# Attention and expert block on one core: one exponential a tile, values loaded whole and split by quarters, keys projected by halves, half-tile release of transposed blocks

## The chip, the core and the metric

The kernel runs on one core of one Trainium2 chip. The metric is the device time of one execution, in microseconds (us). The engines that matter are TensorE (PE in the profile; PEld is its weight load), VectorE (DVE), ScalarE (ACT), GpSimd (POOL) and SyncE (SP), which issues most of the DMAs. Engines run their own instruction streams in order and meet through semaphores.

## The reference, cut to what matters

Only the attention is touched by the change; the mixture of experts behind it is not.

```python
def _L0_gnn_ref(node_matrix, adjacency_matrix, Wks, Wqs, Wvs, Wo):   # node_matrix: layernorm(x), 2048 x 256
    adj = jnp.maximum(adjacency_matrix, jnp.eye(n))
    keys    = jnp.einsum('nj,hjk->hnk', node_matrix, Wks)            # 8 heads, key size 64
    queries = jnp.einsum('nj,hjk->hnk', node_matrix, Wqs)
    values  = jnp.einsum('nj,hjk->hnk', node_matrix, Wvs)
    atts = jnp.einsum('hqk,hmk->hqm', queries, keys) / key_dim ** 0.5
    atts = atts - 1e+16 * (1.0 - adj)[None, :, :]
    atts = jax.nn.softmax(atts, axis=-1)
    return jnp.einsum('hqm,hmk,hko->qo', atts, values, Wo)
x = x + _L0_gnn_ref(_layernorm(x), adj, Wks, Wqs, Wvs, Wo)
x = x + _L0_ffn_ref(_layernorm(x), ...)                              # untouched
```

## The kernel before, in words

A head has 2048 queries and 2048 keys. A step `n` works on a pair of tiles of 128 queries; a head has eight pairs, called c0 to c7 here (`c = n % PAIRS`), and there are 64 steps and three more to empty the pipeline. The steps are written out three times in the program: three ahead of a loop, eight in the loop body (seven rounds of it), the rest behind it. The order inside a step is written by hand, for each engine in its own list: `plan` for PE, `scalar_plan` for ACT, `vector_plan` for DVE. The letters in these lists are the items below.

- S: PE multiplies 128 queries with 1024 keys (four matmuls of 512 columns, L496 and L497) into one of three PSUM slots that are used in turn. DVE adds the mask, writes the scores to `pr` and takes the row maximum (L661); after both halves it makes the bias (`nbias`, L666).
- X: ACT takes the exponential of one half tile in place and sums the row (L566), two for a tile.
- H and L: each half tile of `pr` is split in two 16-bit parts: ACT writes the high one (L577), DVE the low one (L673, which reads `pr` and the high part from SBUF).
- SP then issues a transposing DMA of that half tile into `turned` (L292). It first waits until the values product of two pairs earlier has finished (`s_pv`, L290).
- PV: PE multiplies the values with the transposed weights, 16 key tiles of three matmuls with 256 columns each (L516 to L518). The values `v` are held as three 16-bit parts of 64 columns: the first matmuls take parts one and two together as 128 stationary columns, the third takes part three and 64 columns of zeros.
- E and W: for the pair three steps back ACT copies the product out (L581), DVE makes its low part (L683), PE multiplies with the output weights (L439 to L441, into a slot), ACT scales by the reciprocal row sum (L589), and POOL adds to the result (`xacc`, L412). R on DVE adds the two half sums (L677) and takes the reciprocal (L679).
- K: in c7 PE projects keys and queries of the next head, in two halves of 1024 nodes. ACT and DVE write high and low parts (L554, L555, L644, L647), and POOL issues DMAs that copy the keys to the other 64 partitions (L259).
- The values of the next head come back from DRAM in two halves, both into the same buffer `raw_v`: the first issued in c3, the second in c1 after POOL has begun to split the first one. POOL splits each half with four instructions (L356, L358, L361, L364) in c1 and c2, the first when PE has passed key tile 7 of the last pair of the old head, the second when that pair is finished.

PE waits for both halves of the keys before the first S of a head. The functions that the diff touches follow.

## Time and profile before

| | |
|---|---|
| median of 3 runs | 1231.37 us (1231.29 to 1231.54) |
| the profiled execution's own time | 1231.92 us |
| its span, first to last instruction | 1230.2 us |
| mean granted TensorE clock | 0.911 |
| busy: DVE, PE, ACT, POOL | 987.4, 964.1, 748.9, 313.4 us |
| attention loop, first to last score tile | about 49 to 955 us |
| experts | about 980 to 1230 us |

Busy time is a sum over stages. Read it beside the stretch of one pair or one head, since an engine that is busy 80% of the span can be busy without a gap in most pairs and idle for long in a few. A duration in a row is that of the instruction with its own stalls in it: an instruction that waits for a port looks long, not idle. Matmuls overlap in the pipeline, so what one costs is the distance between two starts, not the duration.

### The profile page before, as it was taken

How to read it: one execution, taken by the hardware profiler on the slowest of the kernel's cores; microseconds unless marked ns; L12 is line 12 of the kernel's file. 1: busy time of each engine (PE TensorE's matmuls, PEld its weight loads, DVE VectorE, ACT ScalarE, POOL GpSimd, SP SyncE). 2: the span in 40 equal slices, each digit the busy share in tenths (PEclk: the TensorE clock that was granted, in tenths of full speed). 3: DMA queues.
4: the chain of work that ended last, by engine and by line, in shares of the span. 5: the costliest groups of instructions: out<-in, count | busy, mean ns of one | idle time of the engine just before them, and what ended most of it. 6: DMA issues, size and time to landing. Idle time of an engine off the chain costs nothing. (4 is left out here: it accounts for less than half of the span.)

```text
span 1230.2 us, 19725 instructions
## 1 busy us (share of the span) xinstructions
PE 964.1 (78%) x5700; PEld 730.4 (59%) x5700; DVE 987.4 (80%) x1769; ACT 748.9 (61%) x1225; POOL 313.4 (25%) x340
## 2 busy tenths in 40 slices
PE   3767887888789877878887898778788585999990
PEld 2645665666567656656665676566566474777760
DVE  7469888898699879888986998698889548888885
ACT  1366777686678667776766787677768331444440
POOL 3120112111311321121113113211311131257761
PEclk8878998999899889989998999899899857999996
DMA  9968997798799879986987998799879599123336
GB/s 151 171 155 146 182 183 149 140 186 156 141 191 177 154 145 188 183 160 136 187 155 142 191 177 156 143 190 182 161 138 184 94 246 333 39 70 103 101 85 222
DMA packets 575787, 196.58 MB, mean 160 GB/s; under 512 B 543296, under 2 KB 566528, under 8 KB 575488
## 3 DMA queue, kind: packets, MB, share of 16 engines
q1 hardware_dynamic: 566784, 171.94, 69.6%
q0 software_dynamic: 8960, 24.13, 9.6%
q8 instruction: 19, 0.31, 0.1%
q14 instruction: 24, 0.20, 0.0%
HBM read 51.32 MB, written 14.68 MB: 54 GB/s over the span
## 5 line engine op out<-in xcount | busy, mean ns | idle before, releaser
L661 DVE CUSTOM_DVE_ANT_0 pr<-slot,mask 128x1024 f32<-128x1024 f32 x256 | 305.5, 1221 | 124.3 <-PE slot L497 100.6
L566 ACT ACTIVATE pr<-pr,nbias 128x1024 f32<-128x1024 f32 x256 | 292.1, 1142 | 131.6 <-DVE nbias L666 120.8
L516 PE MATMUL po<-turned,v 128*128 128x256 f16 x1024 | 290.8, 284 | 72.9 <-POOL v L364 36.6
L673 DVE SCALAR_TENSOR_TENSOR parts<-pr,parts 128x1024 f16<-128x1024 f32 x256 | 306.0, 1237 | 9.0 <-ACT parts L577 8.6
L517 PE MATMUL po<-turned,v 128*128 128x256 f16 x1024 | 288.3, 282 | 0.0
L518 PE MATMUL po<-turned,v 128*128 128x256 f16 x1024 | 287.7, 281 | 0.0
L577 ACT ACTIVATE parts<-pr 128x1024 f16<-128x1024 f32 x256 | 256.5, 1044 | 15.9 <-DMA turned<-parts 15.7
L496 PE MATMUL slot<-kh,q 128*128 128x512 f32 x512 | 231.9, 453 | 28.6 <-DMA kl<-kl 23.0
L497 PE MATMUL slot<-kl,q 128*128 128x512 f32 x512 | 212.0, 414 | 0.0
L516 PEld LDWEIGHTS po<-turned,v 128*128 128x128 bf16 x1024 | 102.7, 100 | 162.9 <-issue 110.2
L412 POOL TENSOR_TENSOR xacc<-xacc,y 128x512 f32<-128x512 f32 x64 | 87.0, 1359 | 420.6 <-ACT y L589 420.5
L496 PEld LDWEIGHTS slot<-kh,q 128*128 128x128 f32 x512 | 103.7, 202 | 47.8 <-issue 28.0
L589 ACT ACTIVATE y<-slot,rinv 128x256 f32<-128x256 f32 x128 | 53.6, 470 | 106.9 <-PE slot L441 106.9
L518 PEld LDWEIGHTS po<-turned,v 128*128 128x128 bf16 x1024 | 103.6, 101 | 15.0
L497 PEld LDWEIGHTS slot<-kl,q 128*128 128x128 f32 x512 | 103.6, 202 | 12.8
L517 PEld LDWEIGHTS po<-turned,v 128*128 128x128 bf16 x1024 | 103.5, 101 | 10.8
L439 PE MATMUL slot<-woh,oh 128*128 128x256 f32 x128 | 42.8, 335 | 84.8 <-DVE ol L683 83.6
L1047 PE MATMUL ps_h<-w,xT 128*128 (+1 forms) x256 | 96.2, 499 | 0.0
L439 PEld LDWEIGHTS slot<-woh,oh 128*128 128x128 f32 x128 | 24.4, 191 | 100.4 <-DVE ol L683 75.6
L1096 ACT ACTIVATE sg<-gg,acts 128x192 f32<-128x192 f32 x64 | 29.1, 455 | 84.0 <-DVE gg L1302 84.0
L1065 PE MATMUL ps_y<-w,teT 96*128 (+1 forms) x256 | 66.2, 381 | 0.0
L677 DVE TENSOR_TENSOR rinv<-rsum 128x2 f32<-128x2 f32 x64 | 59.8, 935 | 0.0
(170 smaller groups left out, 1339.9 us busy)
## 6 DMA issues: line engine op xcount, KB each, us to landing
w<-in_L_ffn_expert_w_dram SPq DMA_DIRECT2D x16, 384.0 KB, 11.0
mask<-in_adj_dram POOLq DMA_DIRECT2D x4, 1024.0 KB, 28.1
v_all<-turned SPq DMA_DIRECT2D x4, 1024.0 KB, 5.3
turned<-parts SPq DMA_TRANSPOSE x256, 4.5
raw_v<-v_all SPq DMA_DIRECT2D x14, 256.0 KB, 2.9
kh<-kh POOLq DMA_DIRECT2D x14, 256.0 KB, 4.1
kl<-kl POOLq DMA_DIRECT2D x14, 256.0 KB, 4.5
w<-in_L_ffn_expert_w_dram SPq DMA_DIRECT2D x16, 192.0 KB, 11.4
```

Source lines behind the costliest of these rows:

```text
L412: pool.tensor_tensor(xt, xt, y[:, :, :], ALU.add).then_inc(s_add, 1)
L439: pe.matmul(o, lh, rh, start=first, stop=False)
L496: pe.matmul(o[:, b * CQ:(b + 1) * CQ], qt, kh[:, cols], start=True, stop=False)
L497: last = pe.matmul(o[:, b * CQ:(b + 1) * CQ], qt, kl[:, cols], start=False, stop=True)
L516: pe.matmul(o, v[:, kt, 0:2 * DK], high, start=(kt == 0), stop=False)
L517: pe.matmul(o, v[:, kt, 0:2 * DK], low, start=False, stop=False)
L518: last = pe.matmul(o, v[:, kt, 2 * DK:4 * DK], high, start=False, stop=(kt == NT - 1))
L566: act.activation(pr[:, i, cols], pr[:, i, cols], ACT.Exp, bias=nbias[:, i:i + 1], scale=EXP_SCALE, accum_out=rsum[:, m % 2, half, j:j + 1] ...
L577: act.activation(parts[:, u % 4, 0, :], pr[:, (2 * m + j) % 4, cols], ACT.Copy, scale=LIFT).then_inc(s_high, 1)
L661: dve.tensor_tensor_reduce(pr[:, i, cols], slots[k % NS][:, :], mask[:, qt, cols], 1.0, -3.0e38, ALU.add, ALU.max, mx[:, i, half:half + 1] ...
L673: dve.scalar_tensor_tensor(parts[:, u % 4, 1, :], pr[:, (2 * m + j) % 4, cols], LIFT, parts[:, u % 4, 0, :], ALU.mult, ALU.subtract).then_ ...
L1047: last = pe.matmul(ps_h[b][:, 0:HID], xT[:, b, j, :], w1[:, e, j, :], start=(j == 0), stop=(j == J - 1))
```

## The change

The edits are these.

- One exponential over the whole tile of 2048 instead of two, and one row sum; so R is the reciprocal alone (it now waits for the exponential itself, with a wait of its own).
- `v` has no zero columns; the third matmul has 64 stationary columns and writes 64 of the 128 output partitions. It stands between the other two.
- `raw_v` holds a whole head; one DMA of 512 KB in c3 loads it. POOL splits it by quarters, all in c1 (and in the 16 instructions that this makes, each of half the size). PE waits for each quarter where it needs it.
- A transposing DMA of the first half waits only for the first half of the product two pairs earlier (`s_pv_half`).
- Keys: PE starts the S of a half when that half is projected and copied. In c7 the projections stand apart, among S and PV; W of c7 goes from the end of the step to its middle; ACT and DVE follow. On POOL the addition goes ahead of the key copies.
- E on DVE goes ahead of the second S of a step; in c0 the first S goes ahead of the eight PV tiles on PE.

```diff
             if last_pair(n):
-                return s[:1] + pv[:2] + s[1:2] + pv[2:4] + s[2:3] + pv[4:6] + s[3:] + pv[6:8] + [("K", 0), ("K", 1)] + pv[8:] + w
+                return s[:1] + pv[:4] + s[1:2] + pv[4:8] + w + s[2:3] + pv[8:12] + [("K", 0)] + s[3:] + pv[12:] + [("K", 1)]
             if n % PAIRS == 0:
-                return pv[:8] + w + s[:1] + pv[8:10] + s[1:2] + pv[10:12] + s[2:3] + pv[12:14] + s[3:] + pv[14:]
+                return s[:1] + pv[:8] + w + s[1:2] + pv[8:12] + s[2:3] + pv[12:] + s[3:]
...
             if last_pair(n):
-                return x_[0] + e + h_[0] + x_[1] + h_[1] + ks + w
+                return x_[0] + e + h_[0] + w + ks[:1] + x_[1] + ks[1:] + h_[1]
...
-            if n % PAIRS == 0:
-                return e + low[0] + r + s + low[1]
-            return s[:2] + e + low[0] + r + s[2:] + low[1] + ks
+            return s[:1] + e + s[1:2] + low[0] + r + s[2:3] + ks[:1] + s[3:] + ks[1:] + low[1]
...
-                    sp.wait_ge(s_pv, p - 1 + off["pair"])
+                    sp.wait_ge((s_pv_half, s_pv)[half], p - 1 + off["pair"])
...
-                        load_v(sp, h + 1 + off["head"], 0)
+                        load_v(sp, h + 1 + off["head"])
...
-                    if c == 1:
-                        sp.wait_ge(s_v, 8 * h + 2 + off["v"])
-                        sp.sem_inc(s_sync_tick)
-                        load_v(sp, h + off["head"], 1)
...
+                def refill(parts_):
+                    if c == 1 and PAIRS <= n < LAST:
+                        for part in parts_:
+                            if part in (0, 2):
+                                pool.wait_ge(s_v_used, 2 * (h - 1) + part // 2 + 1 + off["head2"])
+                            else:
+                                pool.wait_ge((s_pv_half, s_pv)[part // 2], PAIRS * h + off["pair"])
...
+                            split_v(part, raw_v[:, part * QT:(part + 1) * QT, :], 16 * h + 4 * part + off["v"])
...
+                refill((0, 1))
...
+                refill((2, 3))
...
-                            for a in range(2):
-                                k = SLOT[max(n - 1, 0), ("K", a)]
-                                pe.wait_ge(s_free[k % NS], k // NS + 1 + off["buf"])
+                            k = SLOT[max(n - 1, 0), ("K", half)]
+                            pe.wait_ge(s_free[k % NS], k // NS + 1 + off["buf"])
...
+                        if kt % QT == 0 and m % PAIRS == 0:
+                            pe.wait_ge(s_v, 16 * (m // PAIRS) + 4 * (kt // QT + 1) + off["v"])
...
                         pe.matmul(o, v[:, kt, 0:2 * DK], high, start=(kt == 0), stop=False)
-                        pe.matmul(o, v[:, kt, 0:2 * DK], low, start=False, stop=False)
-                        last = pe.matmul(o, v[:, kt, 2 * DK:4 * DK], high, start=False, stop=(kt == NT - 1))
+                        pe.matmul(o[0:DK, :], v[:, kt, 2 * DK:3 * DK], high, start=False, stop=False)
+                        last = pe.matmul(o, v[:, kt, 0:2 * DK], low, start=False, stop=(kt == NT - 1))
...
-                        act.activation(pr[:, i, cols], pr[:, i, cols], ACT.Exp, bias=nbias[:, i:i + 1], scale=EXP_SCALE,
-                                       accum_out=rsum[:, m % 2, half, j:j + 1]).then_inc(s_prob, 1)
+                        act.activation(pr[:, i, :], pr[:, i, :], ACT.Exp, bias=nbias[:, i:i + 1], scale=EXP_SCALE,
+                                       accum_out=rsum[:, m % 2, j:j + 1]).then_inc(s_prob, 1)
...
-                        dve.tensor_tensor(rinv[:, m % 4, :], rsum[:, m % 2, 0, :], rsum[:, m % 2, 1, :], ALU.add).then_inc(s_rsum, 1)
-                        dve.wait_ge(s_rsum, m + 1 + off["pair"])
-                        dve.reciprocal(rinv[:, m % 4, :], rinv[:, m % 4, :]).then_inc(s_rinv, 1)
+                        dve.wait_ge(s_prob, 2 * m + 2 + off["tile"])
+                        dve.reciprocal(rinv[:, m % 4, :], rsum[:, m % 2, :]).then_inc(s_rinv, 1)
```

In a plain step (neither c0 nor c7) this stood on DVE before, from the second S's maximum (`mx`) to the start of the third S; REGISTER_ALU and ISA rows without tiles are waits.

```order
L661 ISA mx 128x1
L665 REGISTER_ALU
L666 TENSOR_SCALAR nbias<-mx 128x1
L683 SCALAR_TENSOR_TENSOR ol<-po,oh 128x256
L672 REGISTER_ALU
L673 SCALAR_TENSOR_TENSOR parts<-pr,parts 128x1024
L672 REGISTER_ALU
L673 SCALAR_TENSOR_TENSOR parts<-pr,parts 128x1024
L677 TENSOR_TENSOR rinv<-rsum 128x2
L678 REGISTER_ALU
L679 RECIPROCAL rinv<-rinv 128x2
```

Now E (`ol`) stands ahead of the second S of the step:

```order
L682 SCALAR_TENSOR_TENSOR ol<-po,oh 128x256
L658 REGISTER_ALU
L661 ISA pr,mx<-slot,mask 128x1024
L661 ISA mx 128x1
L665 REGISTER_ALU
L666 TENSOR_SCALAR nbias<-mx 128x1
L672 REGISTER_ALU
L673 SCALAR_TENSOR_TENSOR parts<-pr,parts 128x1024
L672 REGISTER_ALU
L673 SCALAR_TENSOR_TENSOR parts<-pr,parts 128x1024
L677 REGISTER_ALU
L678 RECIPROCAL rinv<-rsum 128x2
```

E has moved up by one S and one bias, so PE's W, ACT's scaling and POOL's addition can start that much earlier against the two L instructions; the two-input sum of R is gone.

On DVE at the end of c7 and the start of the next c0, before:

```order
L673 SCALAR_TENSOR_TENSOR parts<-pr,parts 128x1024
L643 ISA
L644 TENSOR_TENSOR kl<-slot,kh 64x1024
L645 ISA
L646 REGISTER_ALU
L647 SCALAR_TENSOR_TENSOR q<-slot,q 64x1024
L643 REGISTER_ALU
L644 TENSOR_TENSOR kl<-slot,kh 64x1024
L645 REGISTER_ALU
L646 REGISTER_ALU
L647 SCALAR_TENSOR_TENSOR q<-slot,q 64x1024
L683 SCALAR_TENSOR_TENSOR ol<-po,oh 128x256
```

and now, from the last S of c7 (the first key half stands ahead of these rows) to the first S of c0:

```order
L661 ISA pr,mx<-slot,mask 128x1024
L661 ISA mx 128x1
L665 REGISTER_ALU x2
L666 TENSOR_SCALAR nbias<-mx 128x1
L643 REGISTER_ALU
L644 TENSOR_TENSOR kl<-slot,kh 64x1024
L645 REGISTER_ALU
L646 REGISTER_ALU
L647 SCALAR_TENSOR_TENSOR q<-slot,q 64x1024
L672 REGISTER_ALU
L673 SCALAR_TENSOR_TENSOR parts<-pr,parts 128x1024
```

The two key halves no longer stand back to back, and the second one now stands ahead of the low parts of the tile instead of behind them.

On PE, one key tile of PV behind an S, before:

```order
L497 MATMUL slot<-kl,q 128x512
L516 MATMUL po<-turned,v 128x256
L517 MATMUL po<-turned,v 128x256
L518 MATMUL po<-turned,v 128x256
L516 MATMUL po<-turned,v 128x256
```

and now:

```order
L496 MATMUL slot<-kl,q 128x512
L514 MATMUL po<-turned,v 128x256
L515 MATMUL po<-turned,v 64x256
L516 MATMUL po<-turned,v 128x256
L514 MATMUL po<-turned,v 128x256
```

The count of matmuls and their 256 columns are as before; the middle one writes 64 partitions, so PE goes from 128 stationary columns to 64 and back once in each of the 1024 key tiles.

## Rows read from the trace of the kernel before

**Rows 1.** Windows: pairs c0 to c7 of one head; window, length, busy (count), PEclk, DMA, GB/s

```profile
295.41:305.64 10.23, 10.23 (x60) 7.45 (x58) 7.63 (x12) 5.63 (x9) 0.00 (x0) 0.86 0.55 103
305.64:317.68 12.04, 10.05 (x74) 7.84 (x71) 11.69 (x19) 10.33 (x16) 6.31 (x5) 1.00 0.93 174
317.68:337.01 19.33, 11.91 (x67) 8.59 (x65) 10.27 (x18) 9.63 (x16) 5.81 (x7) 0.74 0.62 123
337.01:348.48 11.47, 10.30 (x73) 7.94 (x71) 11.28 (x18) 9.58 (x16) 1.34 (x1) 1.00 0.98 183
348.48:360.11 11.63, 8.02 (x56) 6.03 (x54) 11.28 (x19) 9.65 (x16) 1.32 (x1) 1.00 0.92 186
360.11:373.70 13.59, 12.27 (x87) 9.61 (x88) 11.36 (x18) 9.85 (x16) 2.41 (x3) 1.00 1.00 188
373.70:385.17 11.47, 9.92 (x72) 7.72 (x71) 11.28 (x19) 9.65 (x16) 1.33 (x1) 1.00 0.99 183
385.17:407.80 22.63, 17.68 (x114) 13.72 (x112) 19.26 (x27) 16.95 (x26) 5.07 (x6) 0.99 0.99 185
```

**Rows 2.** Timeline of DVE in the plain pair c4; start, duration (us), what

```profile
348.48 1.22 DVE L661 CUSTOM_DVE_ANT_0 pr<-slot,mask 128x1024 f32<-128x1024 f32 x1
...
351.10 0.41 DVE L683 SCALAR_TENSOR_TENSOR ol<-po,oh 128x256 fp32r<-128x256 f32 x1
351.43 2.35 DVE L673 SCALAR_TENSOR_TENSOR parts<-pr,parts 128x1024 f16<-128x1024 f32 x2
353.69 1.24 DVE L677 TENSOR_TENSOR rinv<-rsum 128x2 f32<-128x2 f32 x1
...
355.22 1.23 DVE L661 CUSTOM_DVE_ANT_0 pr<-slot,mask 128x1024 f32<-128x1024 f32 x1
```

**Rows 3.** Timeline of POOL, at three places

```profile
309.00 1.38 POOL L361 CAST v<-rest_v 128x512 bf16<-128x512 f32 x1 [0.17 <-POOL rest_v L358]
...
327.02 0.61 POOL L361 CAST v<-rest_v 128x512 bf16<-128x512 f32 x1 [0.17 <-POOL rest_v L358]
...
353.59 1.32 POOL L412 TENSOR_TENSOR xacc<-xacc,y 128x512 f32<-128x512 f32 x1 [10.23 <-ACT y L589]
```

**Rows 4.** Timeline of DVE, beside the first POOL row and without one

```profile
308.59 2.87 DVE L673 SCALAR_TENSOR_TENSOR parts<-pr,parts 128x1024 f16<-128x1024 f32 x2
...
390.38 0.15 DVE L677 TENSOR_TENSOR rinv<-rsum 128x2 f32<-128x2 f32 x1
```

**Rows 5.** Timelines of PE and DVE in c2: waits for the values

```profile
329.02 0.39 PE L516 MATMUL po<-turned,v 128*128 128x256 f16 x1 [5.10 <-POOL v L364]
...
333.27 1.22 DVE L661 CUSTOM_DVE_ANT_0 pr<-slot,mask 128x1024 f32<-128x1024 f32 x1 [7.92 <-PE slot L497]
```

**Rows 6.** Timelines of PE, early c1: W, then S and PV in turn

```profile
308.73 0.39 PE L439 MATMUL slot<-woh,oh 128*128 128x256 f32 x1 [1.99 <-DVE ol L683]
...
309.54 0.39 PE L496 MATMUL slot<-kh,q 128*128 128x512 f32 x1
...
313.96 0.48 PE L496 MATMUL slot<-kh,q 128*128 128x512 f32 x1
...
315.75 0.27 PE L517 MATMUL po<-turned,v 128*128 128x256 f16 x1
315.86 0.27 PE L518 MATMUL po<-turned,v 128*128 128x256 f16 x1
```

**Rows 7.** Timelines of ACT, DVE, POOL, PE: keys of the next head, c7

```profile
392.52 1.02 ACT L554 ACTIVATE kh<-slot 64x1024 fp32r<-64x1024 f32 x1
...
395.82 1.23 DVE L644 TENSOR_TENSOR kl<-slot,kh 64x1024 fp32r<-64x1024 f32 x1
...
400.24 0.52 POOL L259 DMA_DIRECT2D kl<-kl  x1 [1.48 <-DVE kl L644]
...
406.44 0.47 PE L496 MATMUL slot<-kh,q 128*128 128x512 f32 x1 [2.34 <-DMA kl<-kl]
```

**Rows 8.** Timeline of ACT in c5; a wait for a transposing DMA

```profile
363.01 1.06 ACT L577 ACTIVATE parts<-pr 128x1024 f16<-128x1024 f32 x1 [1.36 <-DMA turned<-parts]
```

**Rows 9.** Waits of the whole program: who waited for whom, us, times, longest

```profile
PE po L516 <- POOL v L364: 36.6, 7, 5.7
...
PE slot L496 <- DMA kl<-kl: 23.0, 8, 6.2
```

More of the change, by code:

```diff
@@ L48, in attention_block @@
     HK = SLOT_W // P
+    QT = NT // 4
     WAYS = 2
@@ L120, in attention_block @@
         s_kl = sem("s_kl")
-        s_copied = sem("s_copied")
-        s_copied_first = sem("s_copied_first")
+        s_copied = [sem(f"s_copied{a}") for a in range(2)]
+        s_copied_first = [sem(f"s_copied_first{a}") for a in range(2)]
         s_free = [sem(f"s_free{i}") for i in range(NS)]
@@ L214, in per @@
             return sum(FIRST <= k[0] < FIRST + BODY for k in d)
-        PER = dict(copies=64, half_tile=4 * BODY, tile=2 * BODY, pair=BODY, slot=per(SLOT), buf=per(SLOT) // NS, hi=per(HI),
-                   two_hi=2 * per(HI), turn=16 * BODY // 2, v=8, head=1, head2=2, wo=32)
+        PER = dict(copies=32, half_tile=4 * BODY, tile=2 * BODY, pair=BODY, slot=per(SLOT), buf=per(SLOT) // NS, hi=per(HI),
+                   two_hi=2 * per(HI), turn=16 * BODY // 2, v=16, head=1, raw=16, head2=2, wo=32)
         assert PER["slot"] % NS == 0 and BODY % 4 == 0
@@ L280, in _ @@
             sp.wait_ge(s_vstored, 16 * (NT // TC))
-            sp.wait_ge(s_v, 8)
+            sp.wait_ge(s_v, 16)
             def turn(p, j, half, off):
@@ L349, in split_wo, with split_v @@
                 split(woh[:, :], wol[:, :], raw_o[:, :], s_rawo, (h + 1) * 32 + off["wo"], s_wo, 2 * h + off["head2"])
-            def split_v(half, raw, before):
-                ts = slice(half * (NT // 2), (half + 1) * (NT // 2))
+            def split_v(part, raw, before):
+                ts = slice(part * QT, (part + 1) * QT)
                 first, second, third = (v[:, ts, i * DK:(i + 1) * DK] for i in range(3))
@@ L377, in _ @@
             split_wo(0, zero)
-            for half in range(2):
-                ts = slice(half * (NT // 2), (half + 1) * (NT // 2))
-                pool.wait_ge(s_vcopied, (half + 1) * (NT // 2))
-                if half == 1:
-                    pool.wait_ge(s_v, 4)
-                split_v(half, v_stage[:, 0, ts, :], 4 * half)
+            for part in range(4):
+                ts = slice(part * QT, (part + 1) * QT)
+                pool.wait_ge(s_vcopied, (part + 1) * QT)
+                if part > 0:
+                    pool.wait_ge(s_v, 4 * part)
+                split_v(part, v_stage[:, 0, ts, :], 4 * part)
@@ L412, in step @@
                     pool.tensor_tensor(xt, xt, y[:, :, :], ALU.add).then_inc(s_add, 1)
+                refill((2, 3))
+                if last_pair(n):
+                    for a in range(2):
+                        k = HI[n, ("K", a)]
+                        pool.wait_ge(s_hi, 2 * k + 1 + off["two_hi"])
+                        pool.sem_inc(s_pool_tick)
+                        copy_k(pool, kh, a, s_copied[a])
+                        pool.wait_ge(s_kl, k + 1 + off["hi"])
+                        pool.sem_inc(s_pool_tick)
+                        copy_k(pool, kl, a, s_copied[a])
                 if 3 <= n < LAST:
@@ L419, in step @@
                         split_qk(h + 1, off)
-            attention(pool, step, ("tile", "pair", "v", "head", "head2", "wo", "hi", "two_hi"))
+            attention(pool, step, ("tile", "pair", "v", "head", "head2", "raw", "wo", "hi", "two_hi"))
         @block.tensor
@@ L482, in step @@
                         o = slot(n, it, off)
[L483 to L487 removed]
+                        if jt == 0 and n % PAIRS == 0:
+                            k = SLOT[max(n - 1, 0), ("K", half)]
+                            pe.wait_ge(s_free[k % NS], k // NS + 1 + off["buf"])
                             if n == 0:
[L489 removed]
+                                pe.wait_ge(s_copied_first[half], 32)
                             else:
[L491 removed]
+                                pe.wait_ge(s_copied[half], 32 * (n // PAIRS) + off["copies"])
                         first = (n % PAIRS * 2 + jt) * P
@@ L684, in step @@
                                                  ALU.mult, ALU.subtract).then_inc(s_ol, 1)
-            attention(dve, step, ("slot", "buf", "half_tile", "pair", "hi", "two_hi"))
+            attention(dve, step, ("slot", "buf", "half_tile", "tile", "pair", "hi", "two_hi"))
             dve.wait_ge(s_add, LAST - 2)
```

69 lines of the change are left out of this document (25 added, 44 removed).

## The prediction

> **What bounds the kernel now.** I first cut one head into its pairs with the view of windows, because the page's totals mix stages. The eight pairs of that head take 112.39 us together (10.23 + 12.04 + 19.33 + 11.47 + 11.63 + 13.59 + 11.47 + 22.63), and the loop repeats them seven times [rows 1]. The plain pairs c3, c4 and c6 take 11.5 us with DVE busy 11.28 of them: there DVE is the bound. PE has work for less: W takes 0.81 us (308.73 to 309.54) and one S with four key tiles of PV 2.21 (309.54 to 313.96 are two of them), so a pair is 0.81 + 4 x 2.21 = 9.65 us [rows 6]. So PE has 1.8 us to spare in a plain pair.
>
> The other pairs hold stalls. In c2 PE waits 5.10 us for POOL to split the second half of the values and DVE then waits 7.92 for PE [rows 5]; it happens seven times [rows 9]. While PE waits its clock falls: the granted clock is 0.74 in c2, a stretch partly at the 1.2 GHz level, against 1.00 beside it [rows 1]. In c7 and c0 the next head's keys cost 32.86 us for two pairs. In c5 ACT waits for a transposing DMA [rows 8] and the pair takes 2.1 us more than a plain one.
>
> Last I read the timeline of DVE inside a plain pair for instructions that are longer than their size. The sum of two half sums, 128x2, takes 1.24 us (353.69 to 354.93) [rows 2], and it ends with POOL's addition (353.59 to 354.91) [rows 3]. The same instruction takes 0.15 us where POOL is idle [rows 4]. The same exclusion shows the other way round: POOL's 0.61 us cast takes 1.38 when it meets L, and the two L then take 2.87 us instead of 2.35 [rows 2 to 4]. The two appear not to use their two-input path to SBUF together: whoever comes second waits for the other's instruction to end. **The Trainium skill**, page "GPSIMD Engine Reference", section "Key points", says that GpSimd shares its SBUF interfaces with VectorE and contends with instructions that have two SBUF inputs. By that rule, the reciprocal (one input) is free of it and L is not; the trace agrees for L, and shows no lone reciprocal beside an addition.
>
> **The change, part by part.**
>
> *Row sum and E moved up.* Dropping the sum would take a plain pair from 11.47 to about 11.47 - 1.24 = 10.23, say 10.3 us. But E moves too. Before, E starts at 351.10 and the addition at 353.59, 2.5 us later, as the second L ends (351.43 + 2.35) [rows 2, 3]. Now E is followed by an S and a bias, so the first L starts at E + 0.33 + 1.47 = E + 1.8 and ends at E + 2.95. The addition, still at E + 2.5, arrives in the middle of the first L, waits for its end, and holds up the second L for its own 1.15 (1.32 without the overlap). So what R no longer loses L loses: 10.3 + 1.15 = 11.45 us. Only where the addition comes half a microsecond later does it fall on the second L and then on the reciprocal and S, which have no second SBUF tensor that is read beside it; then the pair is 10.3. I take 11.45 for all pairs, and then a quarter of them at 10.3; the ends are none and all.
>
> *Values.* The load is early and whole and no longer waits for the first split. The quarters are split in c1 as PE frees them; the last is needed for key tile 12 of c2, some 8 us after it was freed. A quarter takes half of the 3.5 us that the four instructions of a half take (325.0 to 328.9), so it is there in time, even with each met by an L. The wait of c2 goes; c1 + c2 become 2 x 11.45, plus 1.0 in c1 for split instructions that meet L (before, two of them cost the L 0.5) = 23.9 instead of 31.37: -7.5.
>
> *The bigger load.* In c3 SP issues the loads ahead of the next transposing DMAs, and c5 pays 2.1 us for it. With 512 KB instead of 256 KB I add 0.9: c5 is 14.5 (from 13.6, the window; ends 13.0 and 15.5).
>
> *Keys by halves.* From the start of c7: DVE gets to E at 1.15, PE ends W at 2.5, then S 0.9, four key tiles 1.3 and twelve matmuls of 512 columns, (4.42 - 24 x 0.11) / 8 = 0.22 each [rows 6], 2.7: 7.4. ACT's two casts of 1.02 end at 9.5, where DVE, there since 8.2, waits 0.9. The second half: S, PV and K on PE until 12.4, cast until 13.4, DVE there at 12.3: 1.1. DVE's own key work is 4 x 1.22 [rows 7]. c7 = 11.45 + 4.9 + 2.0 = 18.35. In c0 the second S needs the copy of the second half, issued at about 15.2; before, such a copy took 6.2 us (400.24 to 406.44) [rows 7], so 21, S 0.9, 22, against 19.9 when DVE is ready: about 1.8 lost, c0 = 13.2. Together 31.6 instead of 32.86: -1.3. If the copies are as quick as 4 us it is -3; if ACT, which now has the key casts around its exponential, is late for L, +3.
>
> *One exponential.* ACT has 9.65 us busy in 11.63 [rows 1] and saves about 0.2 a tile; H stood behind both halves already. Nothing on the path. *Half release:* SP waits mostly for L, so nothing in plain pairs; a little is in the c7 number. *No zero columns:* the matmul streams 256 columns as before and starts come 0.11 us apart [rows 6]; no row of before has 64 stationary columns between 128. If PE first had to empty itself at each change of width, each would cost up to 0.27 - 0.11 = 0.16 us, duration less distance [rows 6]. Bounds are 0 (a shorter weight load is hidden anyway) and 0.16, 32 times a pair. I take 0, the nearest row being plain PV, and price 0.16 as a rival. **The Trainium skill**, "TensorEngine Tiling (Array Packing)", section "Tiling Modes", states: "Changing tiling mode (not just tile) drains the TensorE". No run here shows it; it speaks for the upper bound.
>
> *Sum for a head:* c0 13.2, c1 12.45, c2 11.45, c3 11.45, c4 11.45, c5 14.5, c6 11.45, c7 18.35: 104.3, or 8.1 less. A quarter of eight pairs without the collision gives 8 x 0.25 x 1.15 = 2.3 more: 10.4 a head. Times seven: 73. Start, first head and experts stay. The profiled execution had 1231.92 us, 0.5 above the median: 1231.4 - 73 = 1158, I say 1160 us.
>
> **Rivals.**
>
> 1. *PE empties itself at each change of stationary width* (64 and 128, 32 changes a pair). PE's pair becomes 9.65 + 32 x 0.16 = 14.8 us, and PE is the bound. Head: 8 x 14.8 + 24 x 0.22 = 123.7, plus about 2 of waits, 125.5, 13 more than before: seven heads +92; with 0.10 us of weight load laid bare on each change too it would be +200 or more. Time about 1325, from 1300 to 1460. It decides from 1.8 / 32 = 0.06 us a change on; at 0.10 the head is 8 x 12.85 + 5.3 + 2 = 110, near to no gain. For it: 64 and 128 alternate at the closest spacing that PE has. Against it: no row shows such a stall.
> 2. *The waits only change places.* POOL's sixteen split instructions meet the L of c1 and c2, c5 grows by 3 and c7 with c0 gain nothing: -4 a head, 1203 us. For it: DMA is busy 0.92 to 1.00 in most pairs [rows 1]. Against: the wait of c2 has a single cause, and that is gone.
> 3. *The collision goes nearly everywhere*, because PE, late with its W by half a microsecond, delays the addition: another 6 a head, 1115 us.
>
> **How the numbers follow.** Forecast with its own range 1130 to 1190: 0.50. Rival 3: 0.08. Rival 2, to 1225: 0.12. A small cost per width change that eats most of the gain (0.06 to 0.12 us, 1195 to 1245): 0.08, half of it faster. Rival 1: 0.22. The range takes in the forecast, both milder rivals and the lower part of rival 1: 1115 to 1340. This kernel's runs agree well enough that 0.2% (2.5 us) is told from no change. Faster: 0.50 + 0.08 + 0.12 + 0.03 = 0.73; same 0.03; slower 0.24.
>
> **What would show it.** In the changed profile: no wait of PE for POOL's split in c2 and a granted clock near 1.00 there; c1 + c2 at about 24 us; no DVE row of 128x2 with 1.24 us, but the second L of each pair long by about 1.1 and POOL's addition at 1.7 or more; c7 + c0 at 31.6; c5 at 14.5. The distance of PV starts stays at 0.11 us; if it is 0.2 or more around the 64-column matmul, the forecast is wrong and rival 1 holds. If plain pairs are at 10.3 the collision was misjudged; if DVE has gaps ahead of S in plain pairs, PE or the transposing DMAs bound it.

## The result, and the profile after

The changed kernel takes 1264.52 us in the median of 4 runs (1263.10 to 1265.47), against 1231.33 us before (4 runs on the same chip): ratio 1.0272, with a 95% interval of 1.0255 to 1.0290. It is slower by 33 us. The profiled execution has a span of 1263.5 us and a mean granted clock of 0.948 (before 0.911).

The 33 us, read from the first score tile of each head on DVE: the loop starts 6.4 us earlier, the first head takes 8.0 us more, the next six together 20.7 more, the last head with the experts 11.1 more.

The page of the changed kernel, its parts 1 and 2 and two of its groups (columns: line, engine, operation, count | busy us, mean ns | idle before):

```profile
PE 1149.0 (91%) x5700; PEld 661.0 (52%) x5700; DVE 929.2 (74%) x1705; ACT 718.1 (57%) x969; POOL 336.7 (27%) x403
...
PEclk8969999999999999999999999999999856999996
...
L661 DVE CUSTOM_DVE_ANT_0 pr<-slot,mask 128x1024 f32<-128x1024 f32 x256 | 312.3, 1221 | 180.6 <-PE slot L496 160.3
...
L515 PEld LDWEIGHTS po<-turned,v 128*64 128x64 bf16 x1024 | 109.0, 106 | 196.3 <-issue 167.6
```

PE and DVE have changed roles. Before, PE was busy 964.1 us and DVE 987.4; now PE is at 1149.0 with the same 5700 matmuls, and DVE's score tiles wait 160.3 us for PE's S (100.6 before). The dips of the clock that c2 made in each head are gone: the granted clock of c2 is 1.00 in the windows below, 0.74 in [rows 1].

The windows of one head, pairs c0 to c7 (columns as in rows 1), answer to [rows 1]:

```profile
300.78:315.91 15.13, 13.29 (x62) 7.74 (x62) 10.11 (x17) 9.26 (x13) 1.26 (x1) 0.89 0.74 139
315.91:328.01 12.10, 12.10 (x65) 6.18 (x63) 10.79 (x17) 9.77 (x13) 10.23 (x13) 1.00 0.93 173
328.01:341.28 13.27, 12.99 (x68) 6.77 (x67) 10.21 (x17) 8.62 (x11) 5.10 (x8) 1.00 0.84 158
341.28:354.51 13.23, 13.23 (x71) 6.93 (x70) 10.22 (x17) 9.20 (x12) 1.27 (x1) 1.00 0.85 159
...
367.90:381.20 13.30, 13.30 (x71) 6.94 (x70) 10.18 (x17) 9.30 (x12) 2.36 (x3) 1.00 0.94 175
...
394.43:417.53 23.10, 22.68 (x114) 12.79 (x113) 15.17 (x21) 12.87 (x16) 3.36 (x5) 1.00 0.69 136
```

A plain pair takes 13.23 us, and PE is busy for 13.23 of them, at a granted clock of 1.00 (the 2.4 GHz level). DVE is busy for 10.22 only. c2 has lost its stall (19.33 became 13.27). c1 and c5 stay about as they were (12.10 after 12.04, 13.30 after 13.59), and every other pair has grown. The head takes 116.75 us instead of 112.39.

PE's timeline in the plain pair c3: three S of which the distances give the pair, and one key tile of PV.

```profile
343.49 0.28 PE L514 MATMUL po<-turned,v 128*128 128x256 f16 x1
343.70 0.30 PE L515 MATMUL po<-turned,v 128*64 128x256 f16 x1
343.93 0.28 PE L516 MATMUL po<-turned,v 128*128 128x256 f16 x1
344.05 0.27 PE L514 MATMUL po<-turned,v 128*128 128x256 f16 x1
...
346.42 0.40 PE L495 MATMUL slot<-kh,q 128*128 128x512 f32 x1
...
349.49 0.48 PE L495 MATMUL slot<-kh,q 128*128 128x512 f32 x1
...
352.63 0.47 PE L495 MATMUL slot<-kh,q 128*128 128x512 f32 x1
```

Here is the cost. The durations are nearly those of before, 0.27 to 0.30 us; the distances are not. From the 128-column matmul to the one of 64 columns it is 0.21 us, from there back to 128 columns 0.23, and 0.12 from 128 to 128 (in [rows 6] all are 0.11). Over the whole program the medians are 0.203, 0.229 and 0.120. A key tile takes 0.55 us instead of 0.33, 0.22 more for two changes of width: 0.11 us each. The group of S, PV and its four key tiles then takes 3.07 to 3.14 us (2.21 before), and the pair 0.81 + 4 x 3.13 = 13.3 us. The weight loads (PEld) of these matmuls show the same:

```profile
343.70 0.11 PEld L515 LDWEIGHTS po<-turned,v 128*64 128x64 bf16 x1
343.93 0.10 PEld L516 LDWEIGHTS po<-turned,v 128*128 128x128 bf16 x1
343.94 0.10 PEld L514 LDWEIGHTS po<-turned,v 128*128 128x128 bf16 x1
```

Between two matmuls of 128 columns the weights come one matmul ahead (343.94 for the matmul at 344.05). At a change of width they come only with their own matmul (343.70 and 343.93), on the way in and on the way out.

DVE's timeline in the same pair shows the engine that was the bound before:

```profile
345.24 2.35 DVE L673 SCALAR_TENSOR_TENSOR parts<-pr,parts 128x1024 f16<-128x1024 f32 x2
347.50 0.16 DVE L678 RECIPROCAL rinv<-rsum 128x2 f32<-128x2 f32 x1
...
350.85 1.23 DVE L661 CUSTOM_DVE_ANT_0 pr<-slot,mask 128x1024 f32<-128x1024 f32 x1 [1.91 <-PE slot L496]
```

The row of 1.24 us for 128x2 values [rows 2] is gone, L meets no addition (2.35 us for two), and it brings nothing: the second S waits 1.91 us for PE.

### The profile page after: what moved, and what is told of

It reads as the page before. It is cut to its first block and busy times, and to the rows that moved or that the text cites. A ratio compares the mean times of both kernels' runs of the same rounds, so it can differ in the third digit from the quotient of the medians.

```text
span 1263.5 us, 19636 instructions
## 1 busy us (share of the span) xinstructions
PE 1149.0 (91%) x5700; PEld 661.0 (52%) x5700; DVE 929.2 (74%) x1705; ACT 718.1 (57%) x969; POOL 336.7 (27%) x403
## 5 line engine op out<-in xcount | busy, mean ns | idle before, releaser
L661 DVE CUSTOM_DVE_ANT_0 pr<-slot,mask 128x1024 f32<-128x1024 f32 x256 | 312.3, 1221 | 180.6 <-PE slot L496 160.3
L515 PE MATMUL po<-turned,v 128*64 128x256 f16 x1024 | 305.7, 299 | 0.0
L566 ACT ACTIVATE pr<-pr,nbias 128x2048 f32<-128x2048 f32 x128 | 256.4, 2003 | 79.7 <-DVE nbias L666 71.2
L514 PE MATMUL po<-turned,v 128*128 128x256 f16 x1024 | 283.8, 277 | 17.7 <-DMA turned<-parts 17.7
L516 PE MATMUL po<-turned,v 128*128 128x256 f16 x1024 | 291.3, 285 | 0.0
L495 PE MATMUL slot<-kh,q 128*128 128x512 f32 x512 | 220.4, 431 | 9.6 <-PE slot L441 4.7
L515 PEld LDWEIGHTS po<-turned,v 128*64 128x64 bf16 x1024 | 109.0, 106 | 196.3 <-issue 167.6
L496 PE MATMUL slot<-kl,q 128*128 128x512 f32 x512 | 205.3, 401 | 0.0
L516 PEld LDWEIGHTS po<-turned,v 128*128 128x128 bf16 x1024 | 97.9, 96 | 124.7 <-issue 2.9
L514 PEld LDWEIGHTS po<-turned,v 128*128 128x128 bf16 x1024 | 100.7, 98 | 86.7 <-issue 85.0
L495 PEld LDWEIGHTS slot<-kh,q 128*128 128x128 f32 x512 | 100.6, 196 | 26.7 <-issue 6.0
L973 POOL DMA_INDIRECT expert_results<-yo,give x48 | 48.0, 1001 | 43.6 <-DVE yo L1313 33.2
L962 POOL DMA_INDIRECT xn<-expert_rows,take x48 | 48.0, 999 | 32.4 <-issue 23.0
L439 PE MATMUL slot<-woh,oh 128*128 128x256 f32 x128 | 43.1, 337 | 14.3 <-DVE ol L682 14.3
```

What stands on the lines that cost most here:

```text
L495: pe.matmul(o[:, b * CQ:(b + 1) * CQ], qt, kh[:, cols], start=True, stop=False)
L496: last = pe.matmul(o[:, b * CQ:(b + 1) * CQ], qt, kl[:, cols], start=False, stop=True)
L514: pe.matmul(o, v[:, kt, 0:2 * DK], high, start=(kt == 0), stop=False)
L515: pe.matmul(o[0:DK, :], v[:, kt, 2 * DK:3 * DK], high, start=False, stop=False)
L516: last = pe.matmul(o, v[:, kt, 0:2 * DK], low, start=False, stop=(kt == NT - 1))
L566: act.activation(pr[:, i, :], pr[:, i, :], ACT.Exp, bias=nbias[:, i:i + 1], scale=EXP_SCALE, accum_out=rsum[:, m % 2, j:j + 1]).then_inc(s ...
```

## The experiments

The theory after this profile: each change of the stationary width between 128 and 64 columns costs PE 0.11 us, and all else of the forecast holds. Rivals: the narrow matmul is dear by itself, wherever it stands; or the new order of the keys or of E makes PE late.

Each version stands with its ratio to the kernel before in its own group of runs. The median of the kernel before was 1231.69 us in the group with shared zeros, eight changes, the narrow matmul and the late E; 1230.79 in that with 96 columns, the late addition, the late load and both key halves; and 1236.64 in that with the other four. So across groups the ratios compare better than the times.

**The third matmul 128 columns wide again.** The zero columns of before don't fit beside the whole load of values, so two key tiles share one block of 64 zero columns: an even tile's third part lies before it, an odd one's behind it, and the stacked rows of Wo give the same sum.

```diff
-        v = sb("v", [P, NT, 3 * DK], BF16)
+        v = sb("v", [P, NT, 2 * DK], BF16)
+        v3 = sb("v3", [P, NT // 2, 3, DK], BF16)
...
-                        pe.matmul(o[0:DK, :], v[:, kt, 2 * DK:3 * DK], high, start=False, stop=False)
+                        pe.matmul(o, v3[:, kt // 2, kt % 2:kt % 2 + 2, :].rearrange("p a k -> p (a k)"), high, start=False, stop=False)
```

> The changed kernel with one thing undone: no matmul has 64 stationary columns. Two key tiles share one block of 64 zero columns, so that the third matmul has 128 columns again (the third part stands in the upper or the lower half, which the stacked output weights sum alike). Everything else is as in the changed kernel. Theory A (each change of stationary width between 128 and 64 costs PE about 0.11 us, 0.22 a key tile, and nothing else in the change is slow): PE's pair falls from 13.3 to 9.7 us, DVE bounds again, and the kernel comes to my forecast without the rival, 1130 to 1190 us. Theory B (the order of the items, not the width, slows the kernel): it stays within 10 us of the changed kernel, 1255 to 1265.

Measured: 1153.59 us (1151.90 to 1155.51), ratio 0.9359 (0.9332 to 0.9386). This one edit is worth 111 us against the changed kernel. PE's timeline with it:

```profile
352.48 0.28 PE L521 MATMUL po<-turned,v 128*128 128x256 f16 x1
...
352.71 0.27 PE L523 MATMUL po<-turned,v 128*128 128x256 f16 x1
352.82 0.27 PE L521 MATMUL po<-turned,v 128*128 128x256 f16 x1
```

A key tile is back at 0.34 us, and the order of the items, which is that of the changed kernel, is cleared. Its windows, c3 and c5 of one head:

```profile
312.05:323.12 11.07, 10.03 (x72) 7.92 (x72) 11.00 (x17) 8.98 (x12) 1.52 (x1) 1.00 1.02 189
...
334.37:348.79 14.42, 12.99 (x83) 10.14 (x84) 10.10 (x17) 9.13 (x11) 3.17 (x3) 0.88 1.01 189
```

DVE bounds the plain pair again (11.00 of 11.07). Below this version is called *shared zeros*.

**Eight changes of width a pair instead of 32.** The four narrow matmuls of four key tiles stand back to back, with the same matmuls as in the changed kernel in another order and nothing else changed.

```diff
+                        pe.matmul(o, v[:, k0, 0:2 * DK], moving(k0, 0), start=(k0 == 0), stop=False)
+                        for k in range(k0, k0 + 4):
+                            pe.matmul(o[0:DK, :], v[:, k, 2 * DK:3 * DK], moving(k, 0), start=False, stop=False)
+                        for k in range(k0, k0 + 4):
+                            if k > k0:
+                                pe.matmul(o, v[:, k, 0:2 * DK], moving(k, 0), start=False, stop=False)
+                            last = pe.matmul(o, v[:, k, 0:2 * DK], moving(k, 1), start=False, stop=(k == NT - 1))
```

> The changed kernel with the same matmuls in another order: in each group of four key tiles the four with 64 stationary columns stand back to back, so there are 8 changes of width a pair instead of 32. Theory A, the cost is by the change of width (0.11 us each): a plain pair on PE is 9.65 + 8 x 0.11 = 10.5 us, a little under what DVE needs, and the kernel is within 15 us of the one without any narrow matmul. Theory A', the cost is by the narrow matmul itself (its weight load can't be hidden): 16 x 0.22 a pair remain, a plain pair stays 13.3 us and the kernel stays at 1264.

Measured: 1165.30 us (1163.50 to 1167.61), ratio 0.9456 (0.9431 to 0.9482). PE's timeline:

```profile
318.97 0.28 PE L520 MATMUL po<-turned,v 128*128 128x256 f16 x1
319.18 0.62 PE L522 MATMUL po<-turned,v 128*64 128x256 f16 x4
319.74 0.28 PE L526 MATMUL po<-turned,v 128*128 128x256 f16 x1
```

0.21 us into the narrow group, 0.109 in the median between two narrow ones, 0.205 out of it. So the cost is paid by the change and not by the narrow matmul. PE's plain pair works out to 9.65 + 8 x 0.11 = 10.53; the trace has 10.55. That is less than the 11.08 of shared zeros, whose second L is held up by POOL's addition (shown below); here PE is the bound, the addition comes within the second L instead of at the end of the first, and it is the addition that waits (about 2.0 us instead of 1.27) while both L take their 1.22. In the 21 plain pairs of the second to the eighth head a long L stands in all of shared zeros and in none of this version or of the changed kernel. The 12 us by which this version is slower lie in c0, c5 and c7 (14.2, 15.8 and 19.8 us in the mean, against 13.3, 14.8 and 18.6).

**96 stationary columns.** The third matmul takes 96 columns and writes 96 partitions of the product. The 32 columns more are the upper ones of part two, and part three lands 32 partitions further on, so the product is not the reference's: this version tells of time alone.

```diff
-                        pe.matmul(o[0:DK, :], v[:, kt, 2 * DK:3 * DK], high, start=False, stop=False)
+                        pe.matmul(o[0:96, :], v[:, kt, 3 * DK - 96:3 * DK], high, start=False, stop=False)
```

> The changed kernel with 96 stationary columns instead of 64 in the third matmul (the upper 32 of part two are taken along, so the values product is not the reference's). Theory A1, the cost comes with the 64-column half of the array, a mode of it, that 96 columns don't use: starts are 0.11 us apart again and the kernel is at 1150 to 1160. Theory A2, any change of the stationary width costs, or any load that isn't of 128 columns: 0.22 a key tile as with 64, and 1264.

Measured: 1154.25 us (1153.56 to 1154.77), ratio 0.9376 (0.9354 to 0.9399), the time of shared zeros. PE's timeline:

```profile
344.79 0.27 PE L514 MATMUL po<-turned,v 128*128 128x256 f16 x1
344.90 0.27 PE L515 MATMUL po<-turned,v 128*96 128x256 f16 x1
345.01 0.27 PE L516 MATMUL po<-turned,v 128*128 128x256 f16 x1
```

All distances are 0.11. 96 columns, and 96 partitions written, cost nothing; 64 do. It is not the length of the weight load either: the loads of 96 columns take 0.130 us in the mean, those of 64 in the changed kernel 0.106, those of 128 beside them 0.101. The Trainium skill, "TensorEngine Tiling (Array Packing)", section "Tiling Modes", lists column tiles of 128, 64 and 32 for 128 rows, so that 96 columns would lie in the mode of 128; both traces agree with that reading.

**The narrow matmul in the kernel before,** moved to the middle and nothing else of the change.

```diff
-                        pe.matmul(o, v[:, kt, 0:2 * DK], low, start=False, stop=False)
-                        last = pe.matmul(o, v[:, kt, 2 * DK:4 * DK], high, start=False, stop=(kt == NT - 1))
+                        pe.matmul(o[0:DK, :], v[:, kt, 2 * DK:3 * DK], high, start=False, stop=False)
+                        last = pe.matmul(o, v[:, kt, 0:2 * DK], low, start=False, stop=(kt == NT - 1))
```

> The kernel before with this one part of the change alone: the third matmul has 64 stationary columns, writes 64 partitions and stands between the other two (the zero columns are still in memory, unused). Theory A: PE's pair becomes 9.65 + 3.6 = 13.2 us and is the bound in all plain pairs; the stalls for values and keys stay, partly filled. A head of six plain-like pairs goes from 11.5 to 13.3: +7 to +14 a head, so 1290 to 1340 us. Theory B: no change, 1231.

Measured: 1301.99 us (1300.91 to 1305.00), ratio 1.0566 (1.0537 to 1.0596). The plain pair goes from 11.47 to 13.33 us and the head from 112.7 to 120.9 (means of the second to the seventh). Alone the edit costs 70 us, so no other part of the change is needed for it. PE's timeline in c2, where the granted clock is 0.50, the 1.2 GHz level:

```profile
342.73 0.42 PE L517 MATMUL po<-turned,v 128*64 128x256 f16 x1
343.09 0.40 PE L518 MATMUL po<-turned,v 128*128 128x256 f16 x1
343.28 0.42 PE L516 MATMUL po<-turned,v 128*128 128x256 f16 x1
343.63 0.42 PE L517 MATMUL po<-turned,v 128*64 128x256 f16 x1
```

A key tile takes 0.90 us here. The kernel before, in its own c2 and at the same granted clock of 0.50:

```profile
329.20 0.42 PE L517 MATMUL po<-turned,v 128*128 128x256 f16 x1
...
329.84 0.42 PE L517 MATMUL po<-turned,v 128*128 128x256 f16 x1
```

There it takes 0.64. That is 0.13 a change: at half the clock it costs little more than at the full one.

**E behind the second S again** (in shared zeros, not in c0), for the collision of POOL's addition with L.

```diff
-            return s[:1] + e + s[1:2] + low[0] + r + s[2:3] + ks[:1] + s[3:] + ks[1:] + low[1]
+            return s[:2] + e + low[0] + r + s[2:3] + ks[:1] + s[3:] + ks[1:] + low[1]
```

> As the kernel with shared zero columns, and on DVE the item E stands behind the second S again (but for the first pair of a head). Collision theory (POOL's addition and DVE's instructions with two SBUF inputs exclude each other): with E early the addition comes in the first low part and holds up the second by 1.15 us; with E late it comes at the end of the second low part and meets only the reciprocal, with one input, so plain pairs go from 11.4 to 10.3 us and the kernel is 35 to 60 us faster than its twin with E early. Rival: PE, with only 1.8 us to spare, then waits longer for E and the pair stays at 11 or more; no difference or slower.

Measured: 1180.31 us (1178.22 to 1181.37), ratio 0.9575 (0.9551 to 0.9598): 27 us slower than shared zeros in the same group. DVE's timeline:

```profile
353.92 1.23 DVE L670 CUSTOM_DVE_ANT_0 pr<-slot,mask 128x1024 f32<-128x1024 f32 x1 [0.93 <-PE slot L504]
...
360.53 2.35 DVE L682 SCALAR_TENSOR_TENSOR parts<-pr,parts 128x1024 f16<-128x1024 f32 x2
```

PE's:

```profile
360.67 0.39 PE L447 MATMUL slot<-woh,oh 128*128 128x256 f32 x1 [1.10 <-DVE ol L691]
```

and POOL's addition with what DVE does inside it:

```profile
362.68 1.34 POOL L410 TENSOR_TENSOR xacc<-xacc,y 128x512 f32<-128x512 f32 x1 [8.61 <-ACT y L598]
...
362.80 0.16 DVE L687 RECIPROCAL rinv<-rsum 128x2 f32<-128x2 f32 x1
```

The collision is gone (L at 2.35, the reciprocal at its own 0.16 although the addition runs), but PE now waits 1.10 us for E ahead of its W, and a later S comes 0.93 late to DVE. The plain pair stays at 11.09: one wait has taken the other's place. c7 (20.02 instead of 18.55) and c2 (12.5 instead of 10.8 in the mean) pay the difference.

**POOL's addition behind both L of the step** (in shared zeros): the collision alone, E left early.

```diff
+                    if n <= LAST:
+                        pool.wait_ge(s_low, 4 * n + off["half_tile"])
+                        pool.sem_inc(s_pool_tick)
                     pool.wait_ge(s_y, 2 * m + 2 + off["tile"])
```

> The kernel with shared zero columns, and POOL's addition waits until DVE has finished the two low parts of the step (both are instructions with two SBUF inputs); it then runs beside the reciprocal and the next S, with one SBUF input each. Collision theory: the second low part is no longer 1.1 us longer, plain pairs go from 11.1 to 10.3, a head from 102 to 96 or 97, the kernel from 1154 to 1110 to 1125. Rival (PE, at 9.7 plus its wait for E, or the transposing DMAs at 4 x 2.3 us, bound the pair at about 11 anyway): pairs stay at 10.9 to 11.1 and DVE gets gaps instead, 1145 to 1155.

Measured: 1140.53 us (1138.74 to 1141.68), ratio 0.9260 (0.9236 to 0.9283), 13 us below shared zeros. DVE's timeline in shared zeros, where POOL's addition runs from 352.75 to 354.02:

```profile
351.67 3.43 DVE L680 SCALAR_TENSOR_TENSOR parts<-pr,parts 128x1024 f16<-128x1024 f32 x2
355.03 0.15 DVE L685 RECIPROCAL rinv<-rsum 128x2 f32<-128x2 f32 x1
355.11 1.20 DVE L668 CUSTOM_DVE_ANT_0 pr<-slot,mask 128x1024 f32<-128x1024 f32 x1
```

and with the later addition, which starts at 354.91:

```profile
352.24 2.35 DVE L683 SCALAR_TENSOR_TENSOR parts<-pr,parts 128x1024 f16<-128x1024 f32 x2
```

The collision is 3.43 - 2.35 = 1.08 us, and the plain pairs c3 and c6 fall from 11.08 to 10.00. The head gains only 1.6 us in the mean (102.2 to 100.6), since c5 grows from 14.8 to 15.5 and c7 by 0.6. In c5 PE waits for a transposing DMA, as its timeline shows:

```profile
336.52 0.37 PE L524 MATMUL po<-turned,v 128*128 128x256 f16 x1 [3.62 <-DMA turned<-parts]
```

SP's queue ahead of it issues the loads in between:

```profile
328.14 0.73 SPq L245 DMA_DIRECT2D raw_qk<-in_L_gnn_Wqs_dram  x1
...
329.83 0.35 SPq L253 DMA_DIRECT2D raw_v<-v_all  x1
330.38 1.17 SPq L249 DMA_DIRECT2D raw_o<-in_L_gnn_Wo_dram  x2
331.80 15.83 SPq L291 DMA_TRANSPOSE turned<-parts  x6
```

From 328.14 to 331.80 SP issues no transposing DMA, and the six behind take 15.83 us with one wait of 1.0 us among them, so about 2.5 us each. A pair needs four of them, 9.9 us by this estimate, and lasts 10.0 to 10.7: SP has hardly any room to catch up 3.7 us.

**SP's loads spread over c3, c4 and c6** (beside the late addition).

```diff
+                    if c == 4 and h < H - 1:
                         sp.wait_ge(s_v, 16 * (h + 1) + off["v"])
...
+                    if c == 6 and h < H - 1:
                         sp.wait_ge(s_wo, 2 * (h + 1) + off["head2"])
```

> The kernel with shared zero columns and the addition behind the low parts, and SP issues the loads for the next head in three pairs (queries and keys in c3, values in c4, output weights in c6) instead of all in c3. If the group of five loads in front of the transposing DMAs on SP's queue is what makes c5 14.8 to 15.5 us long, c5 falls to 11 or 12 and c4 and c6 grow by at most 1 each: 1115 to 1130 us. If it is the traffic of the 512 KB load itself, or if each load now costs its own pair as much, the kernel stays at 1135 to 1145.

Measured: 1121.82 us (1119.54 to 1122.96), ratio 0.9079 (0.9049 to 0.9109). In the mean c5 falls from 15.5 to 11.4 us, c6 grows from 10.0 to 11.7, and the head takes 98.1. This is the best version, 9.2% below the kernel before. The load of 512 KB now stands alone in c4, so by itself it is not what made c5 long. Whether it was the 3.7 us in which SP turns nothing, or the traffic of the five loads together, this run doesn't tell apart; SP's rows speak for the first.

**Half of the values loaded late** (in shared zeros: SP issues the second half in c1 behind its transposing DMAs, into its own place, still split by quarters).

```diff
-                        load_v(sp, h + 1 + off["head"])
+                        load_v(sp, h + 1 + off["head"], 0)
...
+                    if c == 1:
+                        load_v(sp, h + off["head"], 1)
```

> The kernel with shared zero columns, but the second half of the next head's values is loaded in the first pair but one of that head, behind its transposing DMAs on SP's queue, as before the change (into a place of its own; split by quarters as in the change). If the early whole load is what removed the stall of that place, c2 gets 5 to 8 us longer and the kernel is at 1190 to 1210. If splitting by quarters alone was enough, it stays within 10 us of 1154.

Measured: 1201.39 us (1195.21 to 1203.91), ratio 0.9750 (0.9710 to 0.9789). c2 takes 18.5 us instead of 10.8. PE's timeline:

```profile
319.43 0.39 PE L524 MATMUL po<-turned,v 128*128 128x256 f16 x1 [6.27 <-POOL v L365]
```

and the waits of the whole program:

```profile
POOL v L357 <- DMA raw_v<-v_all: 68.1, 7, 9.8
```

The wait of [rows 5] is back, seven times (43.1 us in all, 36.6 in [rows 9]). So the late load makes it even where the values are split by quarters, and the early whole load is worth some 48 us. Whether the quarters are needed beside it, no run shows.

**Both key halves before the first S** (in shared zeros, PE's wait alone).

```diff
-                        if jt == 0 and n % PAIRS == 0:
-
-                            k = SLOT[max(n - 1, 0), ("K", half)]
+                        if jt == 0 and half == 0 and n % PAIRS == 0:
+                            for a in range(2):
+                                k = SLOT[max(n - 1, 0), ("K", a)]
```

> The kernel with shared zero columns, but PE waits for both key halves ahead of the first S of a head, with the order of items as changed. My sum gave the release by halves and the new order together only 1.3 us a head, while c7 and c0 were 31.6 to 32.9. Since the second half is projected last in the new order, the first S would now come some 5 us later: c0 gets 3 to 6 us longer, the kernel is at 1175 to 1195. If DVE has enough other work there, below 1165.

Measured: 1178.28 us (1175.30 to 1179.40), ratio 0.9563 (0.9537 to 0.9589), 25 us slower than shared zeros. c7 takes 20.64 instead of 18.55, c0 and c1 together 1.9 more in the mean. In the new order the halves must be waited for apart.

**Two exponentials a tile and the sum of two row sums again** (in shared zeros).

```diff
-            x_ = [[("X", m, j)] if 0 <= m < LAST else [] for m, j in ((n - 1, 1), (n, 0))]
+            x_ = [[("X", m, j, half) for half in range(2)] if 0 <= m < LAST else [] for m, j in ((n - 1, 1), (n, 0))]
...
-                        dve.reciprocal(rinv[:, m % 4, :], rsum[:, m % 2, :]).then_inc(s_rinv, 1)
+                        dve.tensor_tensor(rinv[:, m % 4, :], rsum[:, m % 2, 0, :], rsum[:, m % 2, 1, :], ALU.add).then_inc(s_rsum, 1)
+                        dve.wait_ge(s_rsum, m + 1 + off["pair"])
+                        dve.reciprocal(rinv[:, m % 4, :], rinv[:, m % 4, :]).then_inc(s_rinv, 1)
```

> The kernel with shared zero columns, with two exponentials a tile and the sum of the two half sums on DVE again. The prediction put the single exponential at nothing and the sum at its own 0.15 us where POOL is idle; with E early the addition is over before the sum, so a plain pair goes from 11.1 to about 11.3 and the kernel from 1154 to 1160 to 1170. If ACT's longer tile delays the high part in c7 and c0, more than 1170.

Measured: 1182.93 us (1180.72 to 1186.04), ratio 0.9570 (0.9539 to 0.9600). DVE's timeline:

```profile
445.52 0.15 DVE L686 TENSOR_TENSOR rinv<-rsum 128x2 f32<-128x2 f32 x1
...
445.96 1.23 DVE L669 CUSTOM_DVE_ANT_0 pr<-slot,mask 128x1024 f32<-128x1024 f32 x1
```

From R to the next S are 0.44 us, against 0.08 in shared zeros (355.03 to 355.11): the sum costs 0.15, the rest is its wait and the gap behind it. Plain pairs go to 11.47. c2 grows by 1.3, c1 and c5 by 0.7 and 0.8; which part of the edit does that there, the run doesn't tell.

**No half release** (in shared zeros SP waits for the whole product for both halves).

```diff
-                    sp.wait_ge((s_pv_half, s_pv)[half], p - 1 + off["pair"])
+                    sp.wait_ge(s_pv, p - 1 + off["pair"])
```

> The kernel with shared zero columns, and each transposing DMA of a first half waits again for the whole product of two pairs earlier. The prediction gave the half release nothing in plain pairs: same time, within 5 us of 1154. If PE, which now runs close to DVE, finishes that product only when the low part has long been ready, first halves come later, PE waits for them, and it is 1165 or more.

Measured: 1154.56 us (1152.23 to 1155.62), ratio 0.9349 (0.9320 to 0.9377). No difference, as expected.

**The late addition in the kernel before** (POOL waits for R).

```diff
+                    if n <= LAST:
+                        pool.wait_ge(s_rinv, n + off["pair"])
+                        pool.sem_inc(s_pool_tick)
```

> The kernel before with one wait added: POOL's addition waits until DVE has done the reciprocal of the step, so it no longer meets the sum of the half sums (1.24 us instead of 0.15). Collision theory: plain pairs go from 11.5 to 10.4 us, in five or six pairs of a head, 5 us a head, 1185 to 1195. Rival: PE, transposing DMAs or the later addition (which ACT's next scaling waits for) take the gain: 1220 to 1235.

Measured: 1228.71 us (1227.36 to 1230.10), ratio 0.9941 (0.9921 to 0.9961). DVE's timeline:

```profile
352.51 0.15 DVE L680 TENSOR_TENSOR rinv<-rsum 128x2 f32<-128x2 f32 x1
...
354.73 1.23 DVE L664 CUSTOM_DVE_ANT_0 pr<-slot,mask 128x1024 f32<-128x1024 f32 x1 [0.54 <-PE slot L500]
```

R falls from 1.24 to 0.15 us, yet the plain pair only from 11.47 to about 11.05, since S now waits 0.54 us for PE; and c5 grows by 1.3, so that a head takes 112.5 us, after 112.7. The rival of the expectation came true, with its 1220 to 1235. The ratio's 0.6% is more than the heads show, and the trace doesn't say where the rest lies. My reading, which no run tests, is that with E late, as before the change, the collision stood where DVE would have waited for PE anyway.

## Why the prediction was wrong

**The step that failed** is "I take 0, the nearest row being plain PV" for the matmul of 64 columns. It costs 0.11 us at each change of width, 32 times a pair and 256 times a head: 28 us of PE. DVE had bound the pair at 11.1, so 14 of them show (116 us a head against 102.2). The bounds of the term, 0 to 0.16, held the value; I took an end for which no row of before spoke, since all of its matmuls in PV are 128 wide: the nearest row was of the case without a change of width. The Trainium skill's sentence on changing the tiling mode ("TensorEngine Tiling (Array Packing)", section "Tiling Modes") spoke for a cost, and the traces agree with it so far: starts 0.20 to 0.23 us apart instead of 0.11. That the engine is drained, no run shows.

**Rival 1** had the place of the cost, the bound (PE) and the sign, and its size too large: 0.16 where 0.11 was measured, so 125.5 us a head where 116 came. Its reason, that PE empties itself, is not shown. Its threshold of 0.06 us a change was reckoned against DVE's 11.5; against the 11.08 of shared zeros it is (11.08 - 9.65) / 32 = 0.045. Its own line for 0.10, "110, near to no gain", was 6 too low, for two reasons: 0.11 makes the plain pair 13.2 and not 12.85, and c7 took 23.1 and c0 13.7 to 15.1, together 37 to 38 us, where 2 x 12.85 + 5.3 had been reckoned. The milder band of the forecast, 0.06 to 0.12 us a change, held the measured 0.11, but its 1195 to 1245 us were 20 too low for the same reasons. The two chances, 0.22 and 0.08, were too small: with 1.8 us of cover in a pair and up to 5 us of price, this one term decided the sign, and no row of before spoke for the 0.

**The rest of the sum**, read from shared zeros, which is the change without that term: 1153.6 us against 1160 forecast. That it comes so close is in part luck, as the terms show.

- *Plain pair*: forecast 11.45 with the collision moved to L, 10.3 without it. Measured 11.08 and 10.00. The mechanism was right (L at 3.43, R at 0.15); R was mis-sized. I took off its own 1.24 us, but from R to the next S it was 1.53 (353.69 to 355.22) [rows 2] and is 0.08 now: 11.47 - 1.45 = 10.02, and 1.08 for the collision makes 11.10. That a quarter of the pairs is free of it was wrong for the plain ones: all 21 have it. In the changed kernel itself none has it: the addition starts as the second L ends (in the pair shown, 347.54 and 347.59).
- *One exponential*, "Nothing on the path", with the dropped sum: wrong in size. Undoing it costs 26 to 29 us, most of it through R and c2.
- *Values*: c1 + c2 forecast 23.9, measured 22.2 in the mean; the load was the cause of the stall, as the late load shows. A quarter takes POOL 2.6 us undisturbed (315.92 to 318.48 in the changed kernel) and not half of 3.5, and is still in time. In the changed kernel no PE wait for POOL's split stands in c2 and the clock is 1.00, as said.
- *c5*: forecast 14.5, measured 14.3 to 15.2. The number was right and the reason given for it, the bigger load, was not: with that load alone in c4, c5 is 11.4.
- *Keys*: c7 + c0 forecast 31.6, measured 18.55 + 13.3 = 31.9 in the mean.
- *Half release*: forecast nothing, measured nothing.
- *Start and first head*: forecast to stay; they are 8.1 us shorter together (the second head starts at 174.5 us, before at 182.6).
- *Sum for a head*: forecast 104.3 less 2.3, measured 102.2 in the mean. Here two errors meet: c1 to c4 and c6 are together 2.7 shorter than forecast, and the 2.3 for a quarter of the pairs without the collision did not come.

Rival 2 fell: no wait took the place of c2's. Rival 3's mechanism, a later addition, shows where PE is slower (the version with eight changes, plain pairs of 10.55) or where POOL is told to wait (10.00); its gain of 6 us a head does not, since the head with the late addition still takes 100.6.

What stays open: why a change costs 0.11 us. At each change the weights are loaded no longer one matmul ahead, and the row of the group L515 has 167.6 us of idle time put down to issue. Such idle time alone proves nothing, since shared zeros has 156.5 us of it too, but before the first matmul behind an S. Two readings, an array that is emptied first or a weight load that can't go ahead at a change, were not told apart. The length of the load is ruled out by the 96 columns.

## What to carry to other kernels

Before a matmul is made narrower, look whether its neighbours have the same stationary width: here 128 and 96 mix freely, a 64 between two of 128 costs 0.11 us each way, and the 64 zero columns cost PE nothing (starts 0.109 us apart with them). If the narrow ones must be, put them back to back. Where a term's bounds straddle the slack of its engine, that term decides the sign; it deserves more chance than the absence of rows suggests, and the cheapest experiment is the edit alone.

## What the runs showed of the hardware

- A change between 128 and 64 stationary columns costs 0.11 us at the 2.4 GHz level (medians 0.203 in and 0.229 out, 0.109 without a change) and 0.13 at the 1.2 GHz one; it is paid on the way in and on the way out. Between 128 and 96 there is none, although the load of 96 columns is the longest (0.130 us, 128 columns 0.101, 64 columns 0.106).
- Where the width changes the weight load starts with its own matmul (343.70), elsewhere one matmul ahead (343.94 for 344.05); between two of 64 columns it is ahead too (eight changes: load at 319.211, matmul at 319.318).
- A POOL addition that starts just before DVE's second L holds that L until it ends, 1.08 us of its own 1.27. One that starts within that L waits itself (eight changes, about 2.0 us). A reciprocal inside an addition is untouched, at 0.16 us (362.80).
- Issuing a transposing DMA keeps SP busy for 2.2 us in the median and about 2.5 with what stands between two, so four a pair fill 10 us of a pair of 10 to 11; 3.7 us of loads in one place are felt by PE 8 us later (328.14 to 336.52).
